# Third layer of a graph network: rows turned by DMA transposes from SyncE, a second ScalarE product in odd groups, and the projection by GpSimd in quarters

## The chip, the cores and the metric

One core of one Trainium2 chip runs the whole program. The metric is the device time in microseconds (us) from start to end. The four compute engines are TensorE (PE), VectorE (DVE), ScalarE (ACT) and GpSimd (POOL); SyncE (SP) issues plain DMAs.

## What is computed

A graph network of four layers over 12,500 nodes of 32 features and 200,000 edges sorted by destination. Only the third layer is touched. Cut to what matters:

```python
xs = concat([x[src, :8], x[dst, :8]]);  xv = concat([x[src, 8:], x[dst, 8:]]).reshape(E, 16, 3)
y1, y2 = spherical harmonics of the edge vector        # per edge: 3 and 5 numbers
h = 2**.5 * relu(emb @ W1 / 10**.5)                    # 16 hidden units per edge
w = (h @ W2 / 4).reshape(E, 7, 16, 8)                  # seven 16x8 weights per edge
s_out, g_out, v_out = sums of xs, xv, y1, y2 with w    # 8 + 8 + 24 numbers per edge
edge_ftr = concat([tanh(s_out), tanh(g_out)[:, :, None] * v_out]) * norm
x = x + segment_sum(edge_ftr, dst)
```

Each edge has its own weights `w`, linear in 16 hidden values. The kernel turns this round: TensorE multiplies each edge's features by W2 for all 16 hidden units (768 numbers per edge), and these are multiplied by the edge's hidden values and summed over the 16.

## The kernel before

The edges lie as 128 partitions by 1568 columns, in NCH = 28 **chunks** of JC = 56 columns. A chunk has NG = 14 **groups** of G = 4 columns (128 edges each), and NV = 7 **splits** of two groups. Each engine has its own instruction stream, and `steps` calls its `step2(i, b, c, s)` for every chunk c and step s; semaphores alone order the engines. With a lag of 1 (`behind`), step s works on group s-1. A group goes through these stations:

- **Gather.** GpSimd issues one indirect DMA for each column (`take_rows`, L565), five in a step, for the next chunk. SyncE loads the destination rows, the ten edge attributes (`a10`) and the indices, and stores the output rows (`body2`, L438). VectorE spreads the destination rows by scans in its steps 0 to 3 (L1183).
- **Projection.** In its step 11 VectorE multiplies the vector features with the edge direction and adds the three parts (`project`, L1460), for the whole next chunk.
- **Split.** Each float32 row is split in three bfloat16 parts: ScalarE `split_high` (L701), GpSimd `split_rest` (L573), ScalarE `split_mid` (L711), GpSimd `split_low` (L581). A split serves two groups; its two halves run in two successive steps.
- **Turn.** TensorE turns the group's 12 blocks of 128x128 bfloat16 into PSUM banks 0 and 1 (L923), and ScalarE copies them to the tile `tz` (L725, L726). They go as stationary operands into the matmuls.
- **Columns.** For each of the four columns TensorE does four matmuls of 400 columns (L944) and two of 384 (L949). The results `y` have three places of two banks in PSUM: `place = (0, 1, 0, 2)`, so columns 0 and 2 share one.
- **Products and sums.** ScalarE computes the hidden values (`relu2`, L750) and the product of column 3, in 16 small activations (L744). VectorE computes those of columns 0, 1 and 2 (`product`, L1482), and sums two columns at a time over the 16 (`sum_pair`, L1491).
- **End of a chunk.** ScalarE takes a tanh (L760) in its step 2 of the next chunk, VectorE combines in steps 4 to 6 (`combine2`, L1439) and runs the segment sum by scans in steps 7 and 8 (L1158).

Of the kernel before, what the change touches and what calls it, by code (L numbers as in the profile page):

```python
# [22 lines left out]
P = 128  # L23
# [27 lines left out]
TAKES = 5  # L51
# [32 lines left out]
def graph_kernel(nc, d, out):  # L84
    with ExitStack() as ctx:
# [29 lines left out]
        prod = prod_f[:, 0:4 * 768].rearrange("p (b w) -> p b w", b=4)  # L115
# [174 lines left out]
        def next_split(b, c, s):  # L290

            if isinstance(c, int) and (c == NCH or (c == NCH - 1 and s >= NG - 2)):
                return None
            v = s // 2 + 1
            return (b, c, v) if v < NV else (1 - b, c + 1, 0)
# [38 lines left out]
        def _(sp):  # L334
# [103 lines left out]
            def body2(i, b, c):  # L438
                hold(sp, sem("spread_done2"), c)
                if isinstance(i, int) and b == 0:  # L440
                    sp.wait_ge(sem("spread"), 16 * NT * 3)
                sp.dma_start(dst_rows[:, :].rearrange("p (j w) -> p j w", w=F), spread_rows(b, c)
                             ).then_inc(sem("dst_rows_loaded"), 16)
                hold(sp, sem("split2"), NV * (c - 1))
                load_idx(2, b, c)
# [3 lines left out]
                if not isinstance(i, int):  # L449
                    store_rows(2, i - 1, b, c - 2)  # L450
            chunks(sp, body2)
            store_rows(2, HALF - 1, 0, NCH - 2)
# [26 lines left out]
        def _(pool):  # L479
# [85 lines left out]
            def take_rows(i, b, c, first, last):  # L565
# [3 lines left out]
                for j in range(first, min(last, JC)):  # L569
                    take(zrow(b, ZW)[:, j, ZS:ZS + F], table[2], idx[:, b, j:j + 1]  # L570
                         ).then_inc(sem(f"gathered2_{b}"), 16)
# [14 lines left out]

            def step2(i, b, c, s):
                if s < -(-JC // TAKES) and not (isinstance(c, int) and c >= NCH - 1):
                    take_rows(i if b == 0 else i + 1, 1 - b, c + 1, TAKES * s, TAKES * (s + 1))
# [13 lines left out]
        def _(act):  # L603
# [97 lines left out]
            def split_high(b, c, v):  # L701

                if v == 0:
                    act.wait_ge(sem("ready2"), c + 1)
                after(act, sem("transposed2"), 2 * (c * NV + v) - 2)
# [10 lines left out]
            def step2(i, b, c, s):  # L716
                at = behind(i, b, c, s, 1)
                if at:
                    relu2(at, 0)
                    relu2(at, 1)  # L720
                if behind(i, b, c, s, 0):
                    n = c * NG + s
                    act.wait_ge(sem("transposed2"), n + 1)
                    after(act, sem("column2"), G * (n - 1))
                    copy(tz_b[:, s % 2, :, 0:2, :].rearrange("p j s e -> p j (s e)"), turned01)  # L725
                    copy(tz_b[:, s % 2, :, 2, :], turned2).then_inc(sem("transposed_copied2"), 1)  # L726
                if at:
                    relu2(at, 2)
                nxt = next_split(b, c, s)
                if nxt and s % 2 == 0:  # L730
                    split_high(*nxt)
                elif nxt:
                    split_mid(*nxt)
                if at:
                    relu2(at, 3)
# [935 lines left out]
```

## Time and profile before

| | |
|---|---|
| median of 3 runs | 11796.68 us (11781.13 to 11800.73) |
| the profiled execution | 11808.45 us; span of the trace 11806.6 us |
| third layer's groups (first to last start of L744) | 4599.2 to 7906.0 us |
| busy, whole span | PE 60%, PEld 33%, DVE 57%, ACT 29%, POOL 71% |

The page slices the span in 40 equal parts of 295 us; the third layer fills slices 17 to 26, where VectorE is busy at nine tenths, ScalarE at seven, TensorE at six and GpSimd at six to seven. In the rows below, a group of instructions has its line, engine, operation, the tiles it writes and reads, its shapes and its count, then busy time in us and the mean duration in ns, then the idle time just before it and what ended it. A mean duration includes the tail that the next instruction overlaps: where instructions follow at once, the distance between two starts is the cost.

### The profile page before, as it was taken

The page shows a single profiled execution, that of the slowest core. Times are in us where ns is not written, and L with a number is a line of the kernel's source. Part 1 is how long each engine was busy: PE and PEld are TensorE (multiplying, and loading weights), DVE is VectorE, ACT ScalarE, POOL GpSimd, SP SyncE. Part 2 cuts the span into 40 slices and gives each one's busy share as a digit, 9 for nine tenths or more (in the row PEclk, how much of TensorE's full clock was granted, in tenths as well). Part 3 has the DMA queues.
Part 4 walks back from the last instruction along what each step waited for, and adds up shares of the span by engine and source line. Part 5 has one row for each costly group of instructions (what it writes and reads, how often), then busy time and mean ns, then how long its engine had stood idle before and what let it go on. Part 6 is the DMA issues. An engine that isn't in the chain of part 4 may idle for free.

```text
span 11806.6 us, 125772 instructions
## 1 busy us (share of the span) xinstructions
PE 7106.5 (60%) x37048; PEld 3946.3 (33%) x37048; DVE 6746.2 (57%) x11923; ACT 3396.5 (29%) x11008; POOL 8419.4 (71%) x8378
## 2 busy tenths in 40 slices
PE   2289999436666603666666666654666655666661
PEld 2155555213333301333333333332333323333331
DVE  9623332235555534999999999974444442444442
ACT  0033343100000003777777777760000001000000
POOL 6777777577777767767676767647777775777776
PEclk9976665568888856999999999987888875888886
DMA  3144554111111111111111111101111111111111
GB/s 124 16 60 65 65 67 53 29 22 31 31 31 31 31 35 23 27 27 27 27 24 31 24 30 24 30 15 30 29 29 29 29 29 24 29 29 29 29 29 27
DMA packets 914587, 405.38 MB, mean 34 GB/s; under 512 B 755049, under 2 KB 884982, under 8 KB 913901
## 3 DMA queue, kind: packets, MB, share of 16 engines
q1 hardware_dynamic: 658730, 269.24, 10.5%
q0 software_dynamic: 255424, 131.17, 7.9%
q8 instruction: 174, 2.85, 0.1%
q14 instruction: 259, 2.12, 0.1%
HBM read 229.87 MB, written 169.99 MB: 34 GB/s over the span
## 4 chain that ended last, share of the span: by engine, by line
POOL 52%; issue 22%; DVE 14%; PE 5%; ACT 5%; DMA 1%; DVEq 1%; ACTq 0%; POOLq 0%; SPq 0%
POOL zin L482 32%; POOL ea L482 6%; ACT prod L744 4%; POOL fetched L482 4%; DVE prod L1486 3%; DVE fetched L1496 3%; PE psum L944 3%; DVE att L1496 3%; POOL spread L487 2%; POOL dst_rows L482 2%; POOL att L482 2%; POOL qtemp L482 2%; DVE zout L1158 2%; DVE zin L1183 1%; PE psum L949 1%
## 5 line engine op out<-in xcount | busy, mean ns | idle before, releaser
L482 POOL DMA_INDIRECT zin<-table,idx x5600 | 5471.0, 977 | 1746.5 <-issue 1634.5
L887 PE MATMUL psum<-zin,dst_rows 128*128 128x448 bf16 (+1 forms) x14112 | 3011.8, 371 | 1905.4 <-DVE dst_rows L1278 1902.2
L887 PEld LDWEIGHTS psum<-zin,dst_rows 128*128 128x128 bf16 x14112 | 1400.5, 101 | 3313.1 <-DVE dst_rows L1278 1943.4
L944 PE MATMUL psum<-wz,tz 128*128 128x400 bf16 x6272 | 1483.4, 364 | 1140.6 <-DVE prod L1486 1138.8
L638 ACT ACTIVATE dst_rows<-ident,rest 128x128 f32<-128x128 f32 x675 | 270.3, 401 | 4128.3 <-PE psum L878 4128.2
L744 ACT ACTIVATE prod<-psum,hid 128x48 f32<-128x48 f32 x6272 | 1257.1, 390 | 99.7 <-PE psum L949 77.0
L1486 DVE TENSOR_TENSOR prod<-psum,hid 128x768 f32<-128x768 f32 x1176 | 1081.5, 947 | 238.5 <-ACT hid L754 201.3
L944 PEld LDWEIGHTS psum<-wz,tz 128*128 128x128 bf16 x6272 | 598.2, 105 | 1758.2 <-DVE prod L1486 1268.0
L1317 DVE TENSOR_TENSOR_SCAN zout<-psum,carry,zin 128x56 f32<-128x56 f32 (+1 forms) x1792 | 425.2, 311 | 1265.5 <-DMA zin<-table,idx 1265.5
L605 ACT ACTIVATE tz<-psum 128x512 bf16<-128x512 bf16 (+4 forms) x1205 | 854.5, 754 | 766.9 <-PE psum L853 408.4
L482 POOL DMA_INDIRECT ea<-table,src_idx x728 | 689.0, 946 | 221.8 <-issue 221.8
L949 PE MATMUL psum<-wz,tz 128*128 128x384 bf16 x3136 | 835.8, 351 | 0.0
L1289 DVE TENSOR_TENSOR hid<-psum,dst_rows 128x448 f32<-128x448 f32 (+1 forms) x672 | 419.9, 625 | 716.4 <-PE psum L887 716.4
L867 PEld LDWEIGHTS psum<-w,hid 64*128 64x128 f32 x3136 | 578.5, 275 | 475.9 <-issue 467.0
L1278 DVE TENSOR_TENSOR dst_rows<-psum,part_row 128x896 bf16<-128x896 f32 x675 | 726.7, 1077 | 13.5 <-DVE carry L1324 11.8
L1496 DVE TENSOR_REDUCE fetched<-prod 128x96 f32<-128x1536 f32 x392 | 682.4, 1741 | 1.0 <-ACT prod L744 1.0
L1496 DVE TENSOR_REDUCE att<-prod 128x96 f32<-128x1536 f32 x392 | 682.5, 1741 | 0.0
L1293 DVE TENSOR_REDUCE zin<-hid 128x32 f32<-128x448 f32 (+1 forms) x672 | 634.5, 944 | 23.1
L860 PE MATMUL psum<-tz,w 96*64 96x512 f32 x784 | 647.0, 921 | 0.0
L867 PE MATMUL psum<-w,hid 64*128 64x32 f32 x3136 | 624.2, 354 | 0.0
L482 POOL DMA_INDIRECT fetched<-rows,end_idx x500 | 500.8, 1002 | 157.8 <-issue 150.8
L577 POOL TENSOR_TENSOR rest<-zin,ea 128x768 f32<-128x768 f32 x196 | 323.9, 1652 | 368.9 <-ACT ea L605 366.8
(268 smaller groups left out, 7623.5 us busy)
## 6 DMA issues: line engine op xcount, KB each, us to landing
rows<-zout SPq DMA_DIRECT2D x112, 896.0 KB, 3.9
zin<-table,idx POOLq DMA_INDIRECT x5600
rows<-zout SPq DMA_DIRECT2D x28, 952.0 KB, 3.9
spread<-ea SPq DMA_DIRECT2D x33, 784.0 KB
zin<-in_a SPq DMA_DIRECT2D x28, 896.0 KB
zin<-spread SPq DMA_DIRECT2D x28, 896.0 KB
dst_rows<-spread SPq DMA_DIRECT2D x28, 896.0 KB
ea<-table,src_idx POOLq DMA_INDIRECT x728
```

Source lines behind the costliest of these rows:

```text
L482: return pool.indirect_dma_start(out=dst, out_offset=None, in_=src, in_offset=bass.IndirectOffsetOnAxis(ap=index, axis=0))
L605: return act.activation(dst, src, ACT.Copy)
L744: ins = act.activation(by_hidden[0][:, :, :, k], by_hidden[1][:, :, :, k], ACT.Copy, scale=hid[:, 0, 48 + k:49 + k])
L860: pe.matmul(bank[2 + g % 2][0:64, :], w01[:, :], tz[0:ZW, g % 2, 0:512], start=True, stop=True).then_inc(sem("hidden0"), 1)
L867: ins = pe.matmul(bank[4 + g % 2][:, j * F:(j + 1) * F], hid[0:64, g % 2, j * P:(j + 1) * P], w02[:, :], start=True, stop=True)
L887: ins = pe.matmul(picked_p[odd][:, 0:n], hot_rows[odd][:, way, :], thirds(k)[third][:, way, :], start=(way == 0 and third == 0), stop=(way ...
L944: ins = pe.matmul(y[:, place[j], 1, 0:NB], rows_[1 + r], wz[q][:, NA + r * NB:NA + (r + 1) * NB], start=(r == 0 and q == 0), stop=(r == 1 ...
L949: ins = pe.matmul(y[:, place[j], 0, 0:NA], rows_[0], wz[q][:, 0:NA], start=(q == 0), stop=(q == 1))
L1278: tt(hot_rows[odd], shown_p[odd].unsqueeze(1).broadcast_to([P, WAYS, P]), part_row[:, :].unsqueeze(2).broadcast_to([P, WAYS, P]), ALU.is_equal
L1293: dve.tensor_reduce(zrow(b, table_w[k])[:, POOLED + r, 0:w], line.rearrange("p v w -> p w v"), AX.X, ALU.add).then_inc(sem(f"chosen_row{k} ...
L1486: tt(prod[:, j].rearrange("p (a o k) -> p a o k", a=2, k=16), y[:, place[j], :, 0:NA].rearrange("p a (o k) -> p a o k", k=16), hid[:, 0, 1 ...
L1496: dve.tensor_reduce(eo[b][:, G * g + 2 * q:G * g + 2 * q + 2, :].rearrange("p j w -> p (j w)"), prod[:, 2 * q:2 * q + 2].rearrange("p j (o ...
```

## The change

SyncE turns each group by one DMA transpose from `parts` to `tz`, in place of TensorE and ScalarE. This frees PSUM, so each of the four columns has a place of its own. TensorE and ScalarE now run at lag 0, VectorE stays at lag 1. In odd groups ScalarE also makes the product of column 2 (`scale_tile(s, 2)`, semaphore `act_wide2`), and VectorE makes two products instead of three; `prod` has six places instead of four. The projection moves from VectorE to GpSimd in four quarters, behind the gathers of steps 5, 7, 9 and 10. GpSimd gathers four columns in each of the 14 steps, four steps further ahead. The splits start one step earlier. ScalarE's tanh moves from step 2 to the end of step 3. SyncE's loads for chunk c+2 now go out at steps 2 and 12, and the store of chunk c-1 at step 11, each in the same queue as the transposes.

```diff
-TAKES = 5
+TAKES = 4
+AHEAD = 4
+QUARTER = JC // 4
...
-        prod = prod_f[:, 0:4 * 768].rearrange("p (b w) -> p b w", b=4)
+        prod = prod_f[:, 0:6 * 768].rearrange("p (b w) -> p b w", b=6)
...
-        turned01 = bank[0].bitcast(BF16).rearrange("p (j w) -> p j w", j=G)
-        turned2 = bank[1].bitcast(BF16)[:, 0:G * P].rearrange("p (j w) -> p j w", j=G)
-        y = psum[:, 2 * 512:8 * 512].rearrange("p (j a w) -> p j a w", j=3, a=2)
-        place = (0, 1, 0, 2)
+        y = psum[:, :].rearrange("p (j a w) -> p j a w", j=4, a=2)
+        def vector_products(cc, g):
+            return 5 * NG // 2 * cc + 5 * (g // 2) + 3 * (g % 2)
+        def product_place(g, j):
+            return j if j < 2 else j + 2 * (g % 2)
...
+            v = (s + 3) // 2
...
+            return (b, c, v) if v < NV else (1 - b, c + 1, v - NV)
...
+            def load_dst_rows(c):
                 hold(sp, sem("spread_done2"), c)
...
-                sp.dma_start(dst_rows[:, :].rearrange("p (j w) -> p j w", w=F), spread_rows(b, c)
+                sp.dma_start(dst_rows[:, :].rearrange("p (j w) -> p j w", w=F), spread_rows(0, c)
...
+            for b in range(2):
+                load_idx(2, b, b)
+                load_a10(b, b)
+            sp.wait_ge(sem("spread"), 16 * NT * 3)
+            load_dst_rows(0)
+            load_dst_rows(1)
+            def turn(i, b, c, s):
+                n = c * NG + s
+                if s % 2 == 0:
+                    hold(sp, sem("split2"), c * NV + s // 2 + 1)
+                if not (isinstance(n, int) and n < 2):
+                    hold(sp, sem("column2"), G * (n - 1))
+                blocks = 3 * G * (s % 2)
+                sp.dma_start_transpose(
+                    tz_b[:, s % 2].rearrange("p j s e -> p (j s) e"),
+                    parts[:, (b + s // 2) % 2, blocks:blocks + 3 * G].rearrange("p j k f -> p (j k f)")
+                    ).then_inc(sem(f"transposed2_{s % 2}"), 16)
+                if s == 11 and not (isinstance(c, int) and c == 0):
+                    store_rows(2, i if b else i - 1, 1 - b, c - 1)
+                if isinstance(c, int) and c >= NCH - 2:
+                    return
+                if s == 2:
+                    load_idx(2, b, c + 2)
+                if s == 12:
+                    load_a10(b, c + 2)
+                    load_dst_rows(c + 2)
+            steps(sp, turn, 0)
...
+                         ).then_inc(sem(f"gathered2_{b}_{j // QUARTER}"), 16)
...
+            def project(i, b, c, quarter):
...
+                hold(pool, sem(f"gathered2_{b}_{quarter}"), 16 * QUARTER * (i + 1))
+                if quarter == 0:
+                    hold(pool, sem("spread_done2"), c + 1)
+                    hold(pool, sem(f"loaded2_{b}"), 16 * (i + 1))
+                for k in range(3):
+                    both = z[:, :, ZS + 8 * (k + 1):ZS + 8 * (k + 1) + 48].rearrange(
+                        "p j (h w) -> p j h w", h=2)[:, :, :, 0:8]
+                    first = c * JC + QUARTER * quarter
+                    along_k = ea[:, k, slice(first, first + QUARTER) if isinstance(c, int) else bass.ds(first, QUARTER)]
+                    ins = pool.tensor_tensor((q, *temp)[k], both, along_k.unsqueeze(2).unsqueeze(3).broadcast_to(
+                        [P, QUARTER, 2, 8]), ALU.mult)
+                ins.then_inc(sem("q_steps2"), 1)
+                hold(pool, sem("q_steps2"), 2 * n + 1)
+                pool.tensor_tensor(q, q, temp[0], ALU.add).then_inc(sem("q_steps2"), 1)
+                hold(pool, sem("q_steps2"), 2 * n + 2)
+                pool.tensor_tensor(q, q, temp[1], ALU.add).then_inc(sem("ready2"), 1)
...
+                if s < NG - AHEAD:
+                    if not (isinstance(c, int) and c >= NCH - 1):
+                        take_rows(i if b == 0 else i + 1, 1 - b, c + 1, TAKES * (s + AHEAD), TAKES * (s + AHEAD + 1))
+                elif not (isinstance(c, int) and c >= NCH - 2):
+                    if s == NG - AHEAD:
+                        hold(pool, sem("split_rest"), NV * (c + 1))
+                    take_rows(i + 1, b, c + 2, TAKES * (s + AHEAD - NG), TAKES * (s + AHEAD - NG + 1))
                 if nxt := next_split(b, c, s):
-                    (split_rest if s % 2 == 0 else split_low)(*nxt)
+                    (split_rest if s % 2 else split_low)(*nxt)
+                if s in (5, 7, 9, 10) and not (isinstance(c, int) and c >= NCH - 1):
+                    project(i if b == 0 else i + 1, 1 - b, c + 1, (5, 7, 9, 10).index(s))
...
+            for quarter in range(4):
+                project(0, 0, 0, quarter)
...
+            split_rest(0, 0, 1)
+            take_rows(0, 1, 1, 0, TAKES * AHEAD)
...
+                    act.wait_ge(sem("ready2"), 4 * (c + 1))
+                for parity in range(2):
+                    after(act, sem(f"transposed2_{parity}"), 16 * (c * NV + v - 1))
...
-                at = behind(i, b, c, s, 1)
-                if at:
...
-                if behind(i, b, c, s, 0):
-                    n = c * NG + s
-                    act.wait_ge(sem("transposed2"), n + 1)
-                    after(act, sem("column2"), G * (n - 1))
-                    copy(tz_b[:, s % 2, :, 0:2, :].rearrange("p j s e -> p j (s e)"), turned01)
-                    copy(tz_b[:, s % 2, :, 2, :], turned2).then_inc(sem("transposed_copied2"), 1)
-                if at:
...
+                if isinstance(c, int) and c == NCH:
+                    return
+                n = c * NG + s
+                for j in range(G):
+                    relu2(n, s, j)
+                if nxt := next_split(b, c, s):
+                    (split_high if s % 2 else split_mid)(*nxt)
+                act.wait_ge(sem("relu2"), G * n + G)
+                after(act, sem("summed2"), 2 * n - 2)
+                scale_tile(s, 3)
+                if s % 2:
+                    scale_tile(s, 2)
+                if s == 3 and not (isinstance(c, int) and c == 0):
                     tanh2(1 - b, c - 1)
-            def relu2(at, j):
...
+            def scale_tile(g, j):
+                to, of = [t.rearrange("p a (o k) -> p a o k", k=16) for t in
+                          (prod[:, product_place(g, j)].rearrange("p (a o) -> p a o", a=2), y[:, j, :, 0:NA])]
+                for k in range(16):
+                    ins = act.activation(to[:, :, :, k], of[:, :, :, k], ACT.Copy,
+                                         scale=hid[:, g % 2, 16 * j + k:16 * j + k + 1])
+                ins.then_inc(sem("act_wide2" if j == 2 else "act_product2"), 1)
...
+            def relu2(n, g, j):
+                act.wait_ge(sem("column2"), G * n + j + 1)
+                act.activation(hid[:, g % 2, 16 * j:16 * (j + 1)], y[:, j, 1, 3 * P:NB], ACT.Relu
                                ).then_inc(sem("relu2"), 1)
...
+            split_high(0, 0, 1)
+            steps(act, step2, 0)
...
-                    after(pe, sem("transposed_copied2"), n)
-                    for j in range(G):
-                        for q in range(3):
-                            to = turned01[:, j, q * P:(q + 1) * P] if q < 2 else turned2[:, j]
-                            ins = pe.transpose(to, parts[:, (b + s // 2) % 2, 3 * ((s % 2) * G + j) + q].rearrange(
-                                "p k f -> p (k f)"), ident_b[:, :])
-                    ins.then_inc(sem("transposed2"), 1)
...
+                n, done = c * NG + s, vector_products(c, s)
+                pe.wait_ge(sem(f"transposed2_{s % 2}"), 16 * (NG // 2 * c + s // 2 + 1))
+                for j in range(G):
                     if j == 3:
-                        after(pe, sem("act_product2"), m)
+                        after(pe, sem("act_product2"), n)
+                    elif j == 2 and s % 2 == 0:
+                        after(pe, sem("act_wide2"), NG // 2 * c + s // 2)
                     else:
-                        after(pe, sem("product2"), 3 * m + (0, -1, 1)[j])
-                    rows_ = [tz_b[:, g % 2, j, q] for q in range(3)]
+                        after(pe, sem("product2"), done - (3 if s % 2 else 2) + j + 1)
+                    rows_ = [tz_b[:, s % 2, j, q] for q in range(3)]
...
-                        ins = pe.matmul(y[:, place[j], 0, 0:NA], rows_[0], wz[q][:, 0:NA],
...
-            def project(i, b, c, part):
...
+            def sum_pair(cc, b, g, q):
...
+                n, done = cc * NG + g, vector_products(cc, g)
+                if q == 0:
+                    dve.wait_ge(sem("product2"), done + 2)
                 else:
-                    dve.wait_ge(sem("q_steps2"), 2 * c + 2)
-                    tt(q, q, temp[1], ALU.add).then_inc(sem("ready2"), 1)
...
-            def sum_pair(n, b, g, q):
-                dve.wait_ge(sem("product2"), 3 * n + 2 + q)
-                if q:
+                    if g % 2:
+                        dve.wait_ge(sem("act_wide2"), NG // 2 * cc + g // 2 + 1)
+                    else:
+                        dve.wait_ge(sem("product2"), done + 3)
                     dve.wait_ge(sem("act_product2"), n + 1)
+                pair = product_place(g, 2 * q)
                 dve.tensor_reduce(eo[b][:, G * g + 2 * q:G * g + 2 * q + 2, :].rearrange("p j w -> p (j w)"),
-                                  prod[:, 2 * q:2 * q + 2].rearrange("p j (o k) -> p (j o) k", k=16),
+                                  prod[:, pair:pair + 2].rearrange("p j (o k) -> p (j o) k", k=16),
...
-                    product(n, 0)
+                    product(n, g, 0)
                     if not (isinstance(cc, int) and cc == 0 and g == 0):
-                        sum_pair(n - 1, bb if g else 1 - bb, (g - 1) % NG, 1)
-                    product(n, 1)
-                    after(dve, sem("summed2"), 2 * n)
-                    product(n, 2)
-                    sum_pair(n, bb, g, 0)
+                        sum_pair(cc if g else cc - 1, bb if g else 1 - bb, (g - 1) % NG, 1)
+                    product(n, g, 1)
+                    if g % 2 == 0:
+                        product(n, g, 2)
+                    sum_pair(cc, bb, g, 0)
...
-                if s == 11 and not last:
-                    for part in range(3):
-                        project(ni, nb, c + 1, part)
```

## Rows read from the trace of the kernel before

**Rows 1.** Busy time of each engine, steady stretch: PE, PEld, DVE, ACT, POOL; clock; DMA
```profile
5000.00:7500.00 2500.00, 1628.50 (x10577) 916.93 (x10576) 2327.70 (x3171) 1837.15 (x6778) 1729.73 (x1471) 0.92 0.14 27
```

**Rows 2.** Timeline of SyncE's queue (start, us, what): the store of each chunk
```profile
6320.30 0.35 SPq L381 DMA_DIRECT2D rows<-zout  x1
...
6439.80 0.36 SPq L381 DMA_DIRECT2D rows<-zout  x1
```

**Rows 3.** VectorE's products as a group, 5000 to 7500 us
```profile
L1486 DVE TENSOR_TENSOR prod<-psum,hid 128x768 f32<-128x768 f32 x882 | 810.7, 946 | 169.4 <-ACT hid L754 153.3 <-DVE carry L1162 6.6 <-DVE carry_in L1190 6.6
```

**Rows 4.** Timeline of VectorE: start, duration, instruction, count, [idle before]
```profile
6173.69 0.96 DVE L1486 TENSOR_TENSOR prod<-psum,hid 128x768 f32<-128x768 f32 x1 [0.80 <-ACT hid L754]
...
6191.43 0.95 DVE L1486 TENSOR_TENSOR prod<-psum,hid 128x768 f32<-128x768 f32 x1
...
6193.94 1.83 DVE L1486 TENSOR_TENSOR prod<-psum,hid 128x768 f32<-128x768 f32 x2
6195.67 1.76 DVE L1496 TENSOR_REDUCE fetched<-prod 128x96 f32<-128x1536 f32 x1
6197.33 3.78 DVE L1158 TENSOR_TENSOR_SCAN zout<-keep,carry,zout 128x56 f32<-128x56 f32 x16
...
6201.64 0.96 DVE L1486 TENSOR_TENSOR prod<-psum,hid 128x768 f32<-128x768 f32 x1 [0.31 <-DVE carry L1162]
...
6222.01 1.08 DVE L1472 TENSOR_TENSOR zin<-zin,ea 128x896 f32<-128x896 f32 x1
...
6227.27 0.95 DVE L1486 TENSOR_TENSOR prod<-psum,hid 128x768 f32<-128x768 f32 x1
...
6250.47 0.92 DVE L1486 TENSOR_TENSOR prod<-psum,hid 128x768 f32<-128x768 f32 x1
```

**Rows 5.** Groups of ScalarE's instructions: the copies to tz, 5000 to 7500 us
```profile
L605 ACT ACTIVATE tz<-psum 128x1024 bf16<-128x1024 bf16 x294 | 309.8, 1054 | 93.4 <-PE psum L923 92.4
...
L605 ACT ACTIVATE tz<-psum 128x512 bf16<-128x512 bf16 x294 | 183.9, 626 | 0.0
```

**Rows 6.** Timeline of ScalarE, one group's split_high, product, relus, and a split_mid
```profile
6158.89 1.48 ACT L605 ACTIVATE ea<-zin 128x1536 bf16<-128x1536 f32 x1
...
6160.62 3.21 ACT L744 ACTIVATE prod<-psum,hid 128x48 f32<-128x48 f32 x16 [0.17 <-ACT hid L754]
6163.56 0.38 ACT L754 ACTIVATE hid<-psum 128x16 f32<-128x16 f32 x2
...
6168.07 0.84 ACT L605 ACTIVATE ea<-rest 128x768 bf16<-128x768 f32 x1
```

**Rows 7.** Timeline of TensorE, one column
```profile
6008.95 0.85 PE L944 MATMUL psum<-wz,tz 128*128 128x400 bf16 x4 [0.82 <-DVE prod L1486]
6009.64 0.49 PE L949 MATMUL psum<-wz,tz 128*128 128x384 bf16 x2
```

**Rows 8.** Groups of GpSimd's instructions, 5000 to 7500 us
```profile
L482 POOL DMA_INDIRECT zin<-table,idx x1176 | 1245.2, 1059 | 329.9 <-issue 297.5 <-POOL ea L584 11.8 <-ACT ea L605 11.3
L584 POOL TENSOR_TENSOR ea<-rest,ea 128x768 bf16<-128x768 f32 x148 | 244.6, 1653 | 189.5 <-ACT ea L605 187.4
L577 POOL TENSOR_TENSOR rest<-zin,ea 128x768 f32<-128x768 f32 x147 | 242.8, 1652 | 250.9 <-ACT ea L605 249.4
```

**Rows 9.** Timeline of GpSimd: one gather beside the segment's scans
```profile
6198.14 3.78 POOL L482 DMA_INDIRECT zin<-table,idx  x1 [0.30 <-issue]
```

**Rows 10.** Busy time in windows of 2 us, columns as in rows 1
```profile
6205.00:6207.00 2.00, 1.54 (x5) 0.43 (x4) 2.00 (x3) 1.48 (x9) 1.98 (x2) 0.50 0.91 333
...
6229.00:6231.00 2.00, 2.00 (x8) 0.93 (x7) 2.00 (x3) 1.18 (x2) 0.00 (x0) 0.50 0.00 0
```

**Rows 11.** DMA view, 6221 to 6230 us (40 slices of 0.225 us): a10
```profile
DMA  0000420799999999999999910000000000000000
...
q1 hardware_dynamic: 7328, 0.32, 58.3%
...
zin<-in_a SPq DMA_DIRECT2D x1, 280.0 KB, 5.7
```

More of the change, by code:

```diff
@@ L585, in split_low @@
                                    ALU.subtract).then_inc(sem("split2"), 1)
-            def step2(i, b, c, s):
-                if s < -(-JC // TAKES) and not (isinstance(c, int) and c >= NCH - 1):
-                    take_rows(i if b == 0 else i + 1, 1 - b, c + 1, TAKES * s, TAKES * (s + 1))
+            def project(i, b, c, quarter):
+                at = slice(QUARTER * quarter, QUARTER * (quarter + 1))
+                z = zrow(b, ZW)[:, at, :]
+                q = z[:, :, ZQ:ZS].rearrange("p j (h u) -> p j h u", h=2)
+                temp = [qtemp[:, JC * 24 + m * QUARTER * 16:JC * 24 + (m + 1) * QUARTER * 16].rearrange(
+                    "p (j h u) -> p j h u", h=2, u=8) for m in range(2)]
+                n = 4 * c + quarter
+                if not (isinstance(n, int) and n == 0):
+                    hold(pool, sem("ready2"), n)
+                hold(pool, sem(f"gathered2_{b}_{quarter}"), 16 * QUARTER * (i + 1))
[14 more added lines that the diff above has]
+                pool.tensor_tensor(q, q, temp[1], ALU.add).then_inc(sem("ready2"), 1)
@@ L727, in step2 @@
-                if at:
[L728 to L735, printed above, removed]
-                    _, _, cc, g = at
-                    n = cc * NG + g
-                    act.wait_ge(sem("relu2"), G * n + 4)
-                    after(act, sem("summed2"), 2 * n)
-                    act.wait_ge(sem("column2"), G * n + 4)
-                    by_hidden = [t.rearrange("p a (o k) -> p a o k", k=16) for t in
-                                 (prod[:, 3].rearrange("p (a o) -> p a o", a=2), y[:, place[3], :, 0:NA])]
-                    for k in range(16):
-                        ins = act.activation(by_hidden[0][:, :, :, k], by_hidden[1][:, :, :, k], ACT.Copy,
-                                             scale=hid[:, 0, 48 + k:49 + k])
-                    ins.then_inc(sem("act_product2"), 1)
@@ L747, in step2 @@
-                if s == 2 and not (isinstance(c, int) and c in (0, NCH)):
-                    tanh2(1 - b, c - 1)
-            def relu2(at, j):
-                _, _, cc, g = at
-                act.wait_ge(sem("hidden2"), G * (cc * NG + g) + j + 1)
-                act.activation(hid[:, 0, 16 * j:16 * (j + 1)], y[:, place[j], 1, 3 * P:NB], ACT.Relu
+                if isinstance(c, int) and c == NCH:
[3 more added lines that the diff above has]
+                    relu2(n, s, j)
@@ L762, in _ @@
             split_mid(0, 0, 0)
-            steps(act, step2, 1)
+            split_high(0, 0, 1)
+            steps(act, step2, 0)
             tanh2(1, NCH - 1)
@@ L926, in step2 @@
-                if at:
-                    columns(at, 1)
-            def columns(at, half):
-                _, _, cc, g = at
-                m = cc * NG + g
-                if half == 0:
-                    pe.wait_ge(sem("transposed_copied2"), m + 1)
-                for j in range(2 * half, 2 * half + 2):
+                n, done = c * NG + s, vector_products(c, s)
+                pe.wait_ge(sem(f"transposed2_{s % 2}"), 16 * (NG // 2 * c + s // 2 + 1))
+                for j in range(G):
@@ L948, in columns @@
                     for q in range(2):
[L949 removed]
+                        ins = pe.matmul(y[:, j, 0, 0:NA], rows_[0], wz[q][:, 0:NA],
                                         start=(q == 0), stop=(q == 1))
@@ L952, in _ @@
             pe.wait_ge(sem("weights2_ready"), 1)
-            steps(pe, step2, 1)
+            steps(pe, step2, 0)
             turn_carry(2)
@@ L1527, in _ @@
                 spread_part(2, 0, 0, 0, zrow(0, ZW), pen, part)
-            for part in range(3):
-                project(0, 0, 0, part)
             steps(dve, step2, 1)
-            sum_pair(NCH * NG - 1, 1, NG - 1, 1)
+            sum_pair(NCH - 1, 1, NG - 1, 1)
             for part in range(3):
```

61 lines of the change are left out of this document (11 added, 50 removed).

## The prediction, made before the change was run

> **What bounds the kernel now.** The layer's busy times come first [rows 1]: VectorE works 2327.70 of 2500 us (93%), ScalarE 1837 (73%), GpSimd's spans 1730 (69%), TensorE 1629 (65%, at a mean clock of 0.92). Then the period: two stores of output rows stand 119.5 us apart [rows 2], so a chunk takes some 119 us, a group 8.5, and 28 chunks the 3.3 ms of the layer. Then VectorE's groups [rows 3]: three products in a group, two sums, and idle time before the products ended by ScalarE's relu (153 us in 21 chunks, 7.3 a chunk). But the share is an average over unlike steps, so the timeline decides [rows 4]. A group costs VectorE 5.90 us by itself (6191.43 to 6197.33): a product is worth 0.865 (1.73 for two, 6193.94 to 6195.67) and a sum 1.66. In step 8, 16 scans come on top, and the next product starts at 6201.64. From there six steps (9 to 13 and 0) have no such extra but the projection in step 11 and eight scans in step 0. They take 48.83 us (to 6250.47); less the projection that is 7.3 for a step, where a group alone is 5.90. Nearly all of VectorE's idle time [rows 3] is there (of the 7.3 us a chunk, 0.80 lies in step 5, at 6173.69). Those steps are not VectorE's: the loop over ScalarE and TensorE sets them. So the chunk has two halves with different limits, and what the change is worth differs between them.
>
> **VectorE loses work.** Seven odd groups lose a product of 0.865 us: 6.1 us a chunk. The projection goes: 6222.01 to 6227.27 is 5.26 us [rows 4]. VectorE's busy time falls from 110.8 (2327.70 / 21) to 99.4 us a chunk. If VectorE alone set the pace, that is 11.4 x 28 = 319 us. This is the upper end of the gain.
>
> **ScalarE keeps its load, in another order.** It loses both copies to tz, (309.8 + 183.9) / 21 = 23.5 us a chunk [rows 5], and gains seven products. The 16 activations hold it 2.94 us (6160.62 to 6163.56) and end after 3.21 [rows 6]: 20.6 us. Its loop is what counts. I follow a pair of groups from the end of the odd group's second product (time 0). TensorE's column 2 of the even group waits for exactly that; a column is done 1.18 us after its start (6008.95 to 6009.64 + 0.49) and the next one 1.0 us later [rows 7]. Column 3 ends at 2.2. The relu (0.18) and split_mid (0.84) bring 3.2, the product ends at 6.4. The odd group's column 3 waits for that and ends at 7.7; relu 0.1, split_high 1.39 [rows 6], then the two products, 2.94 + 3.21: 15.3. So a pair can't go under 15.3 us, 7.65 a group, against 7.3 before. ScalarE, not VectorE, is then the bound of the second half.
>
> The clock makes this worse. In the 2 us windows from 6205 and from 6229 the granted clock is 0.50 [rows 10], the 1.2 GHz level, each behind a stretch in which TensorE waited for a long VectorE step. Three columns stand open in each pair. I add 0.6 us a pair, between 0 and 3.5 (all columns at twice their time). Steps 9 to 13 and 0 are three pairs: 3 x 15.9 = 47.7 against 48.83. The projection's 5.26 us thus yields 1.1.
>
> **The first half** (steps 1 to 8) stays VectorE's. Products go in the steps with odd groups, 2, 4, 6 and 8: 0.87 each, but step 2 comes near ScalarE's 7.65, so 0.4 there. Step 5 held 0.80 us of idle time [rows 4] that the earlier columns end. Together 0.4 + 0.87 x 3 + 0.8 = 3.8. Against this stands a **new wait**: combine2 in step 4 waits for the tanh, which ScalarE now issues behind both products of group 3. VectorE has its sums of that group done before the two products of 3 us end. I take 2.5 us, between 0 and 5. Remains 1.3.
>
> **GpSimd.** Gathers: (1245.2 + 297.5) / 21 = 73.5 us a chunk; splits 23.2 [rows 8]; with small gaps some 98 of 119. It gains 20 instructions of 14 x 16 = 224 elements. The nearest row has 768 in 1.652 us [rows 8]; by size that is 0.48, at the most the whole 1.65. I take 0.55, nearer to the size, and two waits of 0.15 in a quarter: 4 x (5 x 0.55 + 0.3) = 12.2 us, between 11 and 34. The sum is 110 us of the new period of 117. Its instructions are in order: behind a quarter stand the next step's gathers and its half of the split, on which ScalarE's split_mid and the next transpose wait. Four gathers (1.31 each), a split (1.8) and a quarter (3.05) are 10.1 us, more than a step, in steps 5, 7, 9 and 10. The last quarter must be done before split_high in step 11. I put 1 us of lateness on the chunk there, between 0 and 9.
>
> There is one more price: a gather beside the segment's 16 scans took 3.78 us in place of 0.95 [rows 9]. VectorE held GpSimd up for 2.8 us. The Trainium skill (SBUF — State Buffer, "Who interferes with whom") says that a VectorE instruction with two SBUF inputs contends with a GpSimd instruction that reads SBUF, and the second one waits. The projection is such an instruction, and the scans of steps 7 and 8 are too; the rule thus speaks against moving it. The sum above does not use it.
>
> **The transposes.** Nothing in the trace is a DMA transpose, so both ends come from copies. Each group turns 12 blocks, 393 KB. In the window from 6205 the DMA engines moved 333 GB/s [rows 10]: 1.2 us. At the other end, the load of a10 shows what small packets cost: its 7328 packets took 17 slices of 0.225 us, 3.8 us, on 16 engines [rows 11], some 8.5 ns each. Output runs of 16 numbers, 32 bytes, would be 12,288 packets: 6.5 us. If each of the 12 blocks paid a whole transfer's fixed time, (5.7 - 3.8) = 1.9 us [rows 11], it were 23 us. On top come 1.9 us to landing. I take 3 us and 1.9, near the large copies, since the rows of the source are 256 bytes. What hides it: the transpose of group n may start when group n-2's columns are done, and its columns are wanted a group later. In the pair above, split_low of GpSimd ends at 5.1, and TensorE wants the result about 12 to 15. So 7 us are free, and 4.9 costs nothing. Behind SyncE's loads of step 12 (3.8 us for a10, and 2.7 for 917 KB of destination rows at 333 GB/s) a transpose lands some 6 us late, still mostly covered.
>
> The Trainium skill (DMA: Bandwidth & Descriptors, "Latency and other measured facts") has 261 GB/s for a DMA transpose with a strided middle dimension. By it the data take 1.5 us, and an estimate from it leaves the sum as it is.
>
> **TensorE** loses 12 transposes a group, which stood in the ScalarE loop; nothing waits on their absence. Its load is no bound. **Once for the layer**: the first projection on GpSimd, 12.2 us, takes the place of 5.3: 7 us more.
>
> **Sum.** 1.1 + 1.3 - 1.0 = 1.4 us a chunk, 28 of them 39, less 7: 32 us gained. The profiled execution's 11808.45 becomes 11776, which lies 11.8 above the median; against 11796.68 that is 11765.
>
> **The rivals.**
> A: the ScalarE loop overlaps better than my pair, and no GpSimd delay comes: 113.5 to 116 us a chunk, that is 3 to 5.5 us less, 85 to 155, in extreme 319. Median case 11670. For it speaks VectorE's 99.4 us; against it the 15.3 us pair. Chance 0.30.
> B, slower: GpSimd becomes the bound. It has 7 us of slack (117 less 110); a projection instruction of 0.95 us in place of 0.55 takes 8 us more, all of it in the crowded steps. It decides from 0.8 us an instruction. Price 3 to 8 us a chunk, 84 to 220: 11900 to 12000. For it speaks [rows 9]; against it that the splits scale with size. Chance 0.14.
> C, slower: the transposes go by 32-byte pieces, 6.5 us and more. From about 4 us of queue time per transpose the 6.5 us of loads in step 12 no longer hide (two transposes stand behind them and 15.3 us hold both); at 6.5 some 5 to 7 us a chunk: 170 us, 11965. Chance 0.12.
> D, much slower: the blocks go one by one. By whole transfers, 23 us a group x 392 = 9.0 ms against 3.3: 17,500 us. Chance 0.07.
> The Trainium skill (VectorE: DVE Perf Modes, "The three transpose paths") gives 1309 ns for one 128x128 block by DMA. Times 12, as a mechanism of this kind, 15.7 us a group, would be 14,600 us.
> E, no effect: the change does not do what it says for VectorE, as the tanh wait of 4 us in place of 2.5 takes back the 1.4 us a chunk; only the 7 us at the start stay: 11804. Its chance is part of the forecast's.
>
> **How the numbers follow.** The forecast with its small terms (11,700 to 11,850) has 0.37. A measurement can tell 0.2%, 24 us, from no change. Of the forecast's 0.37, 0.18 is faster, 0.12 within, 0.07 slower; of rival A all is faster but 0.01; B, C, D are slower but 0.01. Faster 0.47, same 0.14, slower 0.39. The range leaves out D and the far ends of A and B: 11,590 to 12,060.
>
> **What would show it.** Right: sums and products without idle time in steps 1 to 8, and in steps 9 to 0 idle time of VectorE ended by the relu; a pair of 15 to 16 us on ScalarE with its waits on TensorE's columns; transposes landing in 4 to 5 us. Wrong: TensorE waiting for a DMA (C, D), ScalarE waiting at split_high for GpSimd (B), a tanh wait of 5 us.

## The result

The changed kernel takes 12017.03 us (median of 4, 11998.14 to 12023.51) against 11798.7 for the one before (4 runs beside it). The ratio is 1.0185, 95% interval 1.0167 to 1.0203: slower by 218 us. The forecast was 11765, faster by 0.3%. The profiled execution has a span of 11996.1 us. ScalarE's products (L809, once L744) now run from 4576.4 to 8094.8 us, where they ran from 4599.2 to 7906.0: their end moved by 188.8 us and the span by 189.5, so the whole loss lies in the third layer, which itself takes 211.6 us more.

The profile after, same stretch and columns as [rows 1]:

```profile
5000.00:7500.00 2500.00, 1662.16 (x6660) 752.65 (x6660) 2070.01 (x2763) 1736.25 (x8067) 1833.11 (x1786) 0.75 0.38 69
```

VectorE fell from 2328 to 2070 us, and no engine took its place: ScalarE is at 69%, GpSimd at 73%. TensorE does 37% fewer matmuls (mostly the transposes that are gone) in more busy time (1662 us against 1629); its mean granted clock fell from 0.92 to 0.75. Who waited for whom, in us, number of waits and the longest:

```profile
ACT hid L816 <- PE psum L990: 744.6, 500, 2.4
...
PE psum L986 <- ACT prod L809: 462.4, 239, 5.7
DVE prod L1504 <- ACT hid L816: 336.4, 129, 5.2
...
PE psum L986 <- DMA tz<-ea: 213.9, 114, 2.4
...
DVE fetched L1488 <- ACT fetched L822: 38.9, 10, 3.9
DVE att L1488 <- ACT att L822: 38.2, 9, 4.3
```

ScalarE's relu waits for TensorE's column, TensorE for ScalarE's product: the loop of two that the prediction followed. VectorE's idle time before its products grew from 169 us [rows 3] to 347.

The distance between the first products of two steps of VectorE, read from its timeline as in [rows 4] and averaged over 5000 to 7400 us, shows where a chunk lost its 7 us. A few of the experiments stand beside it:

```
step          0    1    2    3     4    5    6     7     8    9    10    11    12   13   chunk
before     8.12 7.86 7.96 8.62  8.53 7.98 8.30  9.57 10.17 8.25  7.06 11.18  8.46 7.05  119.1
after      9.36 8.09 8.73 8.96 12.40 7.38 8.40 10.13 11.25 6.14  9.61  7.99  9.83 7.98  126.3
e2 order   9.00 7.75 7.25 8.36 11.14 7.38 8.89  9.84 11.10 6.14 10.07  6.23 10.51 6.49  120.1
e4 vector  9.38 8.10 8.75 8.56 11.11 7.38 7.33 10.30  9.41 6.14  8.73 11.67  8.00 8.03  122.9
e6 tanh    9.40 8.11 8.75 9.01  8.11 7.62 9.80  9.87 11.17 6.14  9.50  7.91  9.84 8.19  123.4
e7 split   8.31 7.76 7.35 8.46 11.11 7.38 7.96  9.59 10.54 6.14  9.05  7.05 10.19 7.35  118.3
e8 loose   8.20 7.75 7.04 8.40  7.79 7.38 7.90  9.57 10.18 6.14  9.11  6.16 11.02 6.49  113.1
```

(126.3 - 119.1) x 28 = 202 us. Step s of VectorE holds the rest of group s-2's sums, group s-1's products and what the step has besides; a number here is a mean over some 20 chunks.

### The profile page after: what moved, and what is told of

Its sections match the earlier page's. It is cut to its first block, busy times and chain, and to the rows that moved or that the text cites. A ratio compares the mean times of both kernels' runs of the same rounds, so it can differ in the third digit from the quotient of the medians.

```text
span 11996.1 us, 118699 instructions
## 1 busy us (share of the span) xinstructions
PE 7213.6 (60%) x32344; PEld 3754.6 (31%) x32344; DVE 6555.5 (55%) x11587; ACT 3401.3 (28%) x13360; POOL 8706.4 (73%) x8938
## 4 chain that ended last, share of the span: by engine, by line
POOL 52%; issue 21%; ACT 11%; PE 8%; DVE 6%; DMA 1%; DVEq 0%; POOLq 0%; ACTq 0%
POOL zin L515 32%; ACT prod L809 11%; POOL ea L515 6%; PE psum L986 5%; POOL fetched L515 4%; POOL spread L520 2%; POOL dst_rows L515 2%; POOL att L515 2%; POOL qtemp L515 2%; PE psum L990 2%; DVE zout L1199 1%; DVE att L1521 1%; DVE prod L1504 1%; DVE fetched L1521 1%; ACT ea L676 1%
## 5 line engine op out<-in xcount | busy, mean ns | idle before, releaser
L515 POOL DMA_INDIRECT zin<-table,idx x5600 | 5413.7, 967 | 1743.3 <-issue 1638.9
L986 PE MATMUL psum<-wz,tz 128*128 128x400 bf16 x6272 | 1793.5, 423 | 1570.0 <-DMA tz<-ea 681.9
L809 ACT ACTIVATE prod<-psum,hid 128x48 f32<-128x48 f32 x9408 | 1857.6, 434 | 0.1
L986 PEld LDWEIGHTS psum<-wz,tz 128*128 128x128 bf16 x6272 | 679.8, 118 | 2467.3 <-issue 1027.5
L1504 DVE TENSOR_TENSOR prod<-psum,hid 128x768 f32<-128x768 f32 x980 | 914.5, 950 | 591.3 <-ACT hid L816 578.4
L990 PE MATMUL psum<-wz,tz 128*128 128x384 bf16 x3136 | 971.2, 399 | 0.0
L617 POOL TENSOR_TENSOR ea<-rest,ea 128x768 bf16<-128x768 f32 x196 | 323.4, 1650 | 427.8 <-ACT ea L676 427.3
L816 ACT ACTIVATE hid<-psum 128x16 f32<-128x16 f32 x1568 | 304.2, 282 | 1061.7 <-PE psum L990 1057.1
```

Source lines behind the costliest of these rows:

```text
L515: return pool.indirect_dma_start(out=dst, out_offset=None, in_=src, in_offset=bass.IndirectOffsetOnAxis(ap=index, axis=0))
L809: ins = act.activation(to[:, :, :, k], of[:, :, :, k], ACT.Copy, scale=hid[:, g % 2, 16 * j + k:16 * j + k + 1])
L986: pe.matmul(y[:, j, 1, 0:NB], rows_[1 + r], wz[q][:, NA + r * NB:NA + (r + 1) * NB], start=(r == 0 and q == 0), stop=(r == 1 and q == 1))
L990: ins = pe.matmul(y[:, j, 0, 0:NA], rows_[0], wz[q][:, 0:NA], start=(q == 0), stop=(q == 1))
L1504: tt(prod[:, product_place(g, j)].rearrange("p (a o k) -> p a o k", a=2, k=16), y[:, j, :, 0:NA].rearrange("p a (o k) -> p a o k", k=16), ...
```

## One pair of groups, as it ran

ScalarE over one pair, from its timeline (start, duration, instruction, count, [idle before]); the row at 6120.20 is the tanh:

```profile
6105.84 0.18 ACT L816 ACTIVATE hid<-psum 128x16 f32<-128x16 f32 x1 [2.14 <-PE psum L990]
...
6107.49 0.18 ACT L816 ACTIVATE hid<-psum 128x16 f32<-128x16 f32 x1 [1.46 <-PE psum L990]
6107.58 0.84 ACT L676 ACTIVATE ea<-rest 128x768 bf16<-128x768 f32 x1
...
6108.33 3.20 ACT L809 ACTIVATE prod<-psum,hid 128x48 f32<-128x48 f32 x16
...
6112.80 0.18 ACT L816 ACTIVATE hid<-psum 128x16 f32<-128x16 f32 x1 [1.09 <-PE psum L990]
6112.94 1.48 ACT L676 ACTIVATE ea<-zin 128x1536 bf16<-128x1536 f32 x1
...
6114.33 6.27 ACT L809 ACTIVATE prod<-psum,hid 128x48 f32<-128x48 f32 x32
...
6120.20 1.20 ACT L822 ACTIVATE fetched<-fetched 128x896 f32<-128x896 f32 x1
```

and TensorE in the same pair:

```profile
6103.65 1.52 PE L986 MATMUL psum<-wz,tz 128*128 128x400 bf16 x4 [1.76 <-ACT prod L809]
...
6111.59 0.85 PE L986 MATMUL psum<-wz,tz 128*128 128x400 bf16 x4 [1.13 <-ACT prod L809]
...
6114.90 1.51 PE L986 MATMUL psum<-wz,tz 128*128 128x400 bf16 x4 [2.14 <-DMA tz<-ea]
...
6120.65 1.52 PE L986 MATMUL psum<-wz,tz 128*128 128x400 bf16 x4 [1.63 <-ACT prod L809]
```

From 6103.65 to 6120.65 the pair takes 17.0 us. The order of the steps is the one foretold. The relu of column 2 starts 2.19 us after TensorE does, where 1.18 was set down, and that of column 3 another 1.65 later, where it was 1.0: the four matmuls of a column took 1.52 us and not 0.85, the lower of the two clock levels. In the odd group, at full clock, the foretold numbers hold (6111.59 to 6112.80, 1.21 us).

This pair is typical. Read in the same way from 5000 to 7400 us (19 chunks, 133 pairs), column 2 of an even group starts within 0.06 us of the end of ScalarE's products, on average, in each of the seven pairs of a chunk: the loop of ScalarE and TensorE closes everywhere. Named by their even group, the pairs take

```
pair                          0      2      4      6      8     10     12
us                         17.1   17.1   19.7   17.3   20.0   17.8   17.1
of it, TensorE late with
column 3 of the odd group   0.1    0.1    3.2    0.1    2.8    0.1    0.1
```

In pairs 4 and 8 TensorE had waited 2.8 and 2.1 us with column 0 of the odd group for VectorE's product, which comes behind the wait for the tanh in VectorE's step 4 and behind the scans of its steps 7 and 8; in pair 10 ScalarE's split_high starts 0.8 us later than in the others, behind GpSimd's last quarter. The two slow columns take 3.9 us (2.12 + 1.79) where 2.2 was set down. Without that 1.7 a pair of 17.1 us is the 15.3 foretold.

The rows also show what the new order costs at any clock: split_mid and split_high now stand behind the last relu, so in this pair ScalarE idles 2.14 + 1.46 + 1.09 us in front of them and does their 0.8 and 1.4 us of work afterwards. The old kernel had the split between relu 2 and relu 3, in that very wait.

## The experiments

Each is an edit to the changed kernel, with its ratio to the kernel before, timed beside it. The changed kernel stands at 1.0185.

**e1: does TensorE's clock make the loss?**

```diff
                     for q in range(2):
                         ins = pe.matmul(y[:, j, 0, 0:NA], rows_[0], wz[q][:, 0:NA], ...)
+                    if j == 1:
+                        for _ in range(12):
+                            ins = pe.matmul(y[:, j, 0, NA:NA + P], rows_[0], wz[0][:, 0:P], start=True, stop=True)
                     ins.then_inc(sem("column2"), 1)
```

> The changed kernel with 12 matmuls of 128 columns more per group at the end of column 1, into unused PSUM columns, where the old kernel had its 12 transposes. They compute nothing that is used. Clock theory (TensorE, without its transposes, idles in the waits for ScalarE, its granted clock falls from 0.92 to 0.75 in the layer and each column in the ScalarE loop takes up to 1.95 us in place of 1.0): the mean clock of the layer rises to about 0.9 and the kernel gets faster by 80 to 150 us, although TensorE has more to do (12017 to 11870-11940). Order theory (the loop is long because of what waits for what, at any clock): same or up to 30 us slower. Landing theory (TensorE waits for the transposes): same.

Ratio 1.0197 (1.0176 to 1.0218), the same as without. The clock rose from 0.75 to 0.85 (5000 to 7400 us), and ScalarE's waits for columns fell from 714 to 575 us in the same stretch, but it waited 138 us for the extra matmuls themselves (L994):

```profile
5000.00:7400.00 2400.00, 1613.61 (x9543) 880.84 (x9540) 1966.74 (x2630) 1669.12 (x7707) 1764.53 (x1706) 0.85 0.39 69
```

```profile
ACT hid L816 <- PE psum L990: 574.6, 480, 2.1
...
ACT hid L816 <- PE psum L994: 138.4, 48, 4.6
```

The clock theory's gain did not come. The pairs show where it went: pairs 0, 2, 6 and 12 shortened to 16.5 to 16.9 us, but pairs 4 and 8 grew to 20.4 and 21.7. This does not show that the clock is free, since the filler stands in the loop.

**e2: the order of ScalarE's two products.**

```diff
-                scale_tile(s, 3)
                 if s % 2:
                     scale_tile(s, 2)
+                scale_tile(s, 3)
```

> In odd groups ScalarE makes the product of column 2 first, then that of column 3. TensorE's column 2 of the next even group may then start 2.9 us earlier; only column 3 waits for ScalarE's end. Order theory: a pair of groups loses one of its three open columns, 1.0 us at full clock and up to 1.95 at half: 7 x 28 = 196 pairs x 1 to 1.9 us, 150 to 300 us faster (11720 to 11870) where ScalarE's loop decides, perhaps half of that over all steps. Clock theory: the same sign, since fewer columns are open, 100 to 250. Landing theory: no change, as the transposes come no earlier.

Ratio 1.0044 (1.0032 to 1.0056): 1.4 points, (1.0185 - 1.0044) x 11800 = some 165 us less than the changed kernel (the same working gives the gains below). Two lines exchanged undo three quarters of the loss. In the table, steps 2, 3, 4, 11 and 13 fall by 0.6 to 1.8 us. The gain alone does not decide, since both the order theory and the clock theory allowed it, and the clock rose too, from 0.75 to 0.84. What speaks for the order is where it lies: ScalarE's idle time before relu 2 of an even group, the column that may now start earlier, fell from a mean of 1.90 to 0.24 us.

**e3: without the transposes** (all but the first two are left out, so the third layer's result is wrong; the other work stays).

```diff
-                sp.dma_start_transpose(...)
+                if isinstance(n, int) and n < 2:
+                    sp.dma_start_transpose(...)
...
+                if s % 2 == 0:
+                    pe.wait_ge(sem("split2"), c * NV + s // 2 + 1)
```

> No DMA transposes but the first two; TensorE works on the stale rows of tz and waits only for split_low. The output is wrong in the third layer; all other work stays. Landing theory: TensorE's 214 us of waits for tz in 20 chunks (10.7 us a chunk) are the loss: 200 to 300 us faster (about 11750). Order and clock theory: those waits lie beside ScalarE's products for the most part: 0 to 80 us faster.

Ratio 1.0198 (1.0178 to 1.0218): nothing. TensorE's waits in this kernel, 5000 to 7400 us (L990 is the line that was L986):

```profile
PE psum L990 <- ACT prod L811: 602.2, 229, 5.2
...
PE psum L990 <- DVE prod L1508: 305.2, 270, 3.3
```

In the changed kernel the same stretch had 443 us for ScalarE, 159 for VectorE and 204 for the DMA. The 204 us went, and the other two took their place. The landing theory falls: the wait for the transposes lay beside ScalarE's products.

**e4: the projection back on VectorE** (`project` of the kernel before in VectorE's step 11; `ready2` again counts chunks).

> The projection goes back to VectorE's step 11, undivided; all else of the change stays. If GpSimd is the bound (rival B), this is faster by 80 us or more although VectorE gets 5.3 us a chunk back. If the ScalarE loop is the bound, VectorE's 5.3 us a chunk lie in its idle time in step 11 only in part (3.7 us idle there): 20 to 100 us slower.

Ratio 1.0107 (1.0084 to 1.013): 92 us faster than the changed kernel, where the ScalarE-loop theory said slower. That is the size expected if GpSimd were the bound. It was not: in the changed kernel its split_low alone waited 256 us for ScalarE in this stretch, and ScalarE waited 13.6 us for the projection. Giving VectorE work was a gain all the same. The table has the place: step 11 costs 3.7 us more, but steps 4, 6, 8, 10 and 12 cost 1.3, 1.1, 1.8, 0.9 and 1.8 less. In step 8, the changed kernel's timeline of VectorE and GpSimd:

```profile
6154.44 5.64 DVE L1199 TENSOR_TENSOR_SCAN zout<-keep,carry,zout 128x56 f32<-128x56 f32 x16
6154.81 1.12 POOL L639 TENSOR_TENSOR qtemp<-zin,ea 128x224 f32<-128x224 f32 x2
...
6156.11 0.69 POOL L643 TENSOR_TENSOR zin<-zin,qtemp 128x224 f32<-128x224 f32 x1 [0.18 <-POOL qtemp L639]
...
6156.98 0.69 POOL L645 TENSOR_TENSOR zin<-zin,qtemp 128x224 f32<-128x224 f32 x1 [0.18 <-POOL zin L643]
```

16 scans take 5.64 us beside a quarter of the projection; beside a gather they took 3.78 [rows 4, rows 9]. The mean of a scan over 5000 to 7400 us, in the kernel before, in the changed kernel and in e4 (the line number differs):

```profile
L1158 DVE TENSOR_TENSOR_SCAN zout<-keep,carry,zout 128x56 f32<-128x56 f32 x672 | 157.3, 313 | 0.0
```

```profile
L1199 DVE TENSOR_TENSOR_SCAN zout<-keep,carry,zout 128x56 f32<-128x56 f32 x608 | 188.9, 386 | 0.0
```

```profile
L1168 DVE TENSOR_TENSOR_SCAN zout<-keep,carry,zout 128x56 f32<-128x56 f32 x640 | 165.3, 335 | 0.0
```

The contention is real, 0.05 us a scan between the changed kernel and e4, and it falls on VectorE. In step 8 the 16 scans take 5.6 us in the changed kernel and 3.8 in e4, which is the 1.8 that this step falls by. The Trainium skill (SBUF — State Buffer, "Who interferes with whom") says that a VectorE instruction with two SBUF inputs contends with a GpSimd instruction that reads SBUF. These rows agree, with 386 ns a scan against 335. The scans account for 1.8 of the 7 us that steps 4, 6, 8, 10 and 12 gain together; what the other 5 are is not shown.

**e5: three products on VectorE again** (`product(n, g, 2)` in every group, no `scale_tile(s, 2)`, the waits to match).

> VectorE makes three products in every group again; DMA transposes and GpSimd's projection stay. Order theory (the ScalarE loop with the second product last is the loss): the loop of a pair is 3.1 us and one open column shorter, VectorE has 0.87 us more per odd group and is the bound of steps 0 to 8 again: 100 to 200 us faster than the changed kernel, 11820 to 11920. If ScalarE's order did not matter, VectorE's 7 x 0.87 = 6 us a chunk would show: up to 100 us slower.

Ratio 0.9934 (0.9912 to 0.9956): 296 us faster than the changed kernel, more than the 100 to 200 expected, and faster than the kernel before. Of the parts taken back one at a time, the second ScalarE product, in the place where it was put, costs most.

**e6: tanh in step 2.**

```diff
-                if s == 3 and not (isinstance(c, int) and c == 0):
+                if s == 2 and not (isinstance(c, int) and c == 0):
```

> ScalarE's tanh goes back from the end of step 3 to the end of step 2. VectorE's wait for it in step 4 (77 us in 19 chunks, 4.1 a chunk) goes, ScalarE has 1.2 us more in an even group. Tanh theory: step 4 falls from 12.4 us by 2 to 4, the kernel by 50 to 110 us (11910 to 11970). If ScalarE's loop takes it back at once: under 30 us.

Ratio 1.0128 (1.0106 to 1.0149): 67 us, as expected. Step 4 fell by 4.3 us, but step 6 rose by 1.4. The expectation named ScalarE's loop as what could take a part back; that step 6 is this is not shown.

**e7: the split between relu 2 and relu 3.**

```diff
-                for j in range(G):
+                for j in range(3):
                     relu2(n, s, j)
                 if nxt := next_split(b, c, s):
                     (split_high if s % 2 else split_mid)(*nxt)
+                relu2(n, s, 3)
```

> ScalarE's half of the split goes back between relu 2 and relu 3, where the old kernel had it; all else of the change stays. In an even group split_mid (0.8 us) and in an odd group split_high (1.4 us) then run while TensorE makes column 3. Order theory: 1.5 to 2.2 us a pair less where ScalarE's loop decides, over some 100 to 196 pairs 150 to 350 us faster (11680 to 11870). Clock theory alone (each column is simply slow): the same places gain more, not less. If GpSimd is the bound: under 50 us.

Ratio 1.0009 (0.9998 to 1.0021): 208 us. One line moved takes nearly the whole loss back. Two waits shrink, 5000 to 7400 us. ScalarE's idle time before relu 3 falls from a mean of 1.31 us a group to 0.28, the wait that the split now fills, while that before relu 2 stays (1.11 and 1.05). And GpSimd's split_low, which needs split_mid, waits 86 us in place of 256. The split of the 208 us between the two is open, and the clock, at 0.81, may have a share.

```profile
ACT hid L817 <- PE psum L991: 519.4, 380, 3.3
...
POOL ea L617 <- ACT ea L676: 85.6, 51, 3.8
```

**e8 and e9: all three orders together.** In odd groups ScalarE goes relu 0 to 2, split_high, product of column 2, relu 3, product of column 3; in even ones the split stands before relu 3; tanh in step 2. e8 has GpSimd's projection, e9 VectorE's.

> DMA transposes and the second product stay, with ScalarE's order loosened (split before relu 3; in odd groups the product of column 2 before relu 3, that of column 3 last), tanh in step 2 and the projection on VectorE. If order, tanh and the contention of GpSimd's projection with VectorE's scans are the three losses, they add up: VectorE is the bound again with 7 x 0.87 = 6.1 us a chunk less than before the change, 113 us a chunk: 11620 to 11720, faster than the kernel before. If the transposes or the clock hold it back: over 11780.

> The second product stays, ScalarE's order is loosened as in e9, tanh in step 2, but the projection is GpSimd's. Contention theory (GpSimd's projection stretches VectorE's scans and comes late for split_high, more than VectorE's 5.3 us are worth): 20 to 100 us slower than e9, 11755 to 11835. If the projection on GpSimd is a gain once ScalarE is no longer the bound: 11600 to 11720.

e9: ratio 0.9937 (0.9916 to 0.9958), 11735 us, 15 above the range expected if the three losses added up. e8: ratio 0.9878 (0.986 to 0.9895), 11650 us: the fastest of all, 149 us below the kernel before, with every part of the change in it. The expectation of the contention theory fails: here GpSimd's projection is a gain of 0.6% (e9 to e8), where it was a loss of 0.8% in the changed kernel (e4). Its busy times and waits, 5000 to 7400 us:

```profile
5000.00:7400.00 2400.00, 1628.58 (x7119) 755.51 (x7120) 2137.56 (x2948) 1873.78 (x8614) 1980.36 (x1914) 0.83 0.43 77
```

```profile
ACT hid L819 <- PE psum L993: 427.5, 410, 3.3
...
ACT ea L676 <- POOL zin L645: 67.7, 21, 4.7
```

ScalarE is at 78%, GpSimd at 83% and VectorE at 89%. ScalarE's waits for columns went from 714 us to 428. A new one is split_high's wait for the projection, 3.2 us a chunk, in step 12 of the table (11.02).

**e10: of the change, mostly the transposes** (three products and the projection on VectorE, split between, tanh in step 2). **f1: e5 with the same looser ScalarE.**

> Of the change only the DMA transposes are left, with the earlier split, the spread gathers and four places in PSUM: three products and the projection are VectorE's, split between relu 2 and 3, tanh in step 2. VectorE has the same work as before the change, 110.8 us a chunk. If the transposes themselves are the gain, this is faster than before by up to 150 us (11650 to 11780), since the idle time of the old steps 9 to 13 goes. If they bring nothing: 11800.

> Three products on VectorE, GpSimd's projection, split between relu 2 and 3, tanh in step 2: e5 with a looser ScalarE. If ScalarE's order still costs in e5: 11620 to 11700. If GpSimd is e5's bound (its busy time there is 83%, and TensorE waits 20 us a chunk for transposes that wait for split_low): no change, 11700 to 11750.

e10: 0.9892 (0.9875 to 0.9909), 11663 us; f1: 0.9903 (0.9886 to 0.9921), 11678 us. The transposes, with the freed PSUM places, the lag of 0 and the earlier splits and gathers that go with them, are worth 1.1% by themselves, in ScalarE's old order. The other two parts add at most 0.1 to 0.2% on top (e8), with intervals that overlap. f1 gained 0.3% on e5 and lies in the range for the case that ScalarE's order still costs in e5.

**e11: e8 with e1's extra matmuls.**

> e8 with 12 extra matmuls of 128 columns per group at the end of column 1, as in e1. They cost 0.8 us of a group's column 1. Clock theory: the granted clock of the layer rises by 0.05 to 0.1 and the other columns gain more than the extra work costs: faster than e8 by 20 us or more. If the clock is no loss of its own: same or slower by up to 60 us.

Ratio 0.9931 (0.991 to 0.9951): 0.5% slower than e8 at a clock of 0.89 in place of 0.83. The gain that the clock theory asked for does not come here either, again with the filler in the loop.

## Why the prediction was wrong

- **The second half (steps 9 to 13 and 0) was right in kind.** ScalarE's loop with TensorE sets its pace, and the pair's 15.3 us held (17.1 less 1.7 for the slow columns). These steps were to gain 1.1 and lost 0.8 (50.1 to 50.9). The 48.83 that the prediction started from is one chunk; the mean is 50.1.
- **"I add 0.6 us a pair": mis-sized.** Measured 1.7, inside the stated 0 to 3.5. A pair takes 17.1 us where nothing else is late, and not 15.9.
- **"The first half (steps 1 to 8) stays VectorE's": this is the step that failed.** A gain of 1.3 us a chunk was foretold; these steps lost 6.4 (69.0 to 75.3). That is 7.7 us of the 8.6 by which the chunk missed. With pairs of 17.1 us, 8.6 a group, the loop of ScalarE and TensorE closes in every pair, not only in those of the second half. VectorE's long steps are no longer the pace by themselves; what they delay (pairs 4 and 8) comes on top of the loop.
- **What the 15.3 us held was not asked.** The split's move behind relu 3 was in the diff, its cost was inside the 15.3 us, and it was not seen as a loss of cover. e7 prices it at 208 us, with what came of it for GpSimd.
- **The tanh wait** was foretold at 2.5 us between 0 and 5; it measured (38.9 + 38.2) / 19 = 4.1. The price of this was in the list of rivals (E).
- **Contention of the projection with the scans** was named and left out of the sum. Steps 6 and 8 did not fall by 0.87 but rose by 0.1 and 1.1. In step 8 the scans account for it (e4: 9.41, against the 9.3 that the forecast implies). In step 6, e4 has 7.33 against 7.4; there the cause is open.
- **GpSimd** took 3.5 us for a quarter from its first start to its last end (3.05 foretold), its instructions 0.57 to 0.73 us (0.55 foretold). ScalarE waited 0.7 us a chunk for it at split_high, where 1 was set down. Rival B's condition, 0.8 us an instruction, was thus not met, and GpSimd was not the bound; the projection there cost 92 us all the same (e4).
- **The transposes** were close: 1.43 us to issue on SyncE, TensorE starts 4.4 us after the issue at 6110.50 (4.9 foretold). Leaving them out gave nothing (e3).
- The range, 11590 to 12060, holds the 12017, but no rival had this mix: the forecast's own loop, longer and in both halves, with the tanh and the contention on top.

What stays open is the share of the clock. 1.7 us a pair for 196 pairs is 333 us, an upper estimate from the trace of what the slow columns cost. The reordered kernels e2 and e7 ran at 0.84 and 0.81 in place of 0.75, so a part of their gains may be the clock's. Both tests of the clock raised it, and both had their filler in the loop; one with filler off the loop was not made. Nor do the single prices add up: 208, 165, 92 and 67 us are more than the 218 lost, since each edit changes what the others are worth.

## What to carry to other kernels

When work leaves the bounding engine, write out the loop of the next one with its waits, and look in the diff for every instruction that used to run inside such a wait: here one line between two relus was worth 208 us, two lines exchanged 165. An engine at 69% busy set the pace here, because it takes turns with another. The value of a part depends on what else holds the pace: the same projection on GpSimd was a loss of 92 us before the order was mended and a gain of some 70 after.

## What was not expected of the hardware

A DMA transpose of 12 blocks of 128x128 bfloat16 moves rows of 256 bytes: the hardware queue had 585,648 packets in 2500 us against 159,936 before; less the other loads and stores of 20 chunks (152,320) that is 1564 for each of 277 transposes, or 12 x 128 and a few. It lands in some 4.4 us. The gathers did not get slower beside it: issuing one took GpSimd 1019 ns on average, against 1059 before [rows 8]. And 16 scans took 5.64 us beside GpSimd's short instructions of the projection and 3.78 beside a gather, so here the projection slows VectorE's scans, where the gather was the one that was held up (3.78 us in place of 0.95 [rows 9]).
